# Computing only the two chosen experts of each token, sorted into chunks, in a two-layer block kernel

### Which function is being tuned?

```python
HID = [128, 256, 384, 512, 128, 256, 384, 512]
TOP_K = 2
h = x @ down_w + down_b                                   # 256 -> 128
logits = x @ router_w + router_b - COST_LAMBDA * cost
topv, topi = jax.lax.top_k(jax.nn.softmax(logits, axis=-1), TOP_K)
gate = jax.nn.softmax(topv, axis=-1)
out = jnp.zeros_like(h)
for k in range(TOP_K):
    mask = jax.nn.one_hot(topi[..., k], E, dtype=h.dtype)
    acc = jnp.zeros_like(h)
    for e, (w1, b1, w2, b2) in enumerate(expert_params):
        hm = h * mask[..., e:e + 1]
        acc = acc + (_gelu(_gelu(hm) @ w1 + b1) @ w2 + b2)
    out = out + acc * gate[..., k:k + 1]
out = out + 0.1 * (_gelu(_gelu(h) @ shared_w1 + shared_b1) @ shared_w2 + shared_b2)
out = out @ up_w + up_b
out = out + (_gelu(x) @ core_w + core_b)
```

### What does the change do?

The tokens of an FFN are sorted on the chip. The 1024 pairs of token and chosen expert get places in 15 chunks of 128; `CAP` gives each chunk as many hidden tiles as the largest expert that can fall in it needs, 47 in all. Ranks come from a matmul with a triangle of ones and some 20 small VectorE steps (`places`). GpSimd writes the token rows to their places in DRAM by 8 indirect DMAs, the rows are read back chunk by chunk and transposed, and the outputs go to DRAM and are fetched by 8 more indirect DMAs, after which VectorE weighs and adds them. The weights of each chunk are loaded from a table in DRAM by an index that SyncE reads, into a ring of 32 tiles. Router, shared expert and sorting of the next FFN (`DISPATCH`) stand among the expert slots of the current one (`TAIL`); the finish of the previous one stands in `HEAD`. The first FFN and the last have their dispatch alone. One PSUM bank, `F[3]`, serves every step of dispatch and finish. The shared expert is computed for all tokens as before.

```diff
-RING = 8
-
-SHARED = -1
-UNITS = [0, 1, SHARED, 3, 2, 4, 7, 5, 6]
-
...
+ORDER = sorted(range(NE), key=lambda e: TILES[e])
+CAP = [1, 1, 2, 2, 3, 3, 3] + [4] * 8
+NCH = len(CAP)
+PLACES = NCH * P
+AT = [sum(CAP[:c]) + (1 if c >= 7 else 0) for c in range(NCH)]
+NQ = (AT[-1] + CAP[-1]) // 4
+RING = 4
+WRING = 32
+WT = 2 * P + 1
+LOADS = [range(0, 7), range(7, 11), range(11, NCH)]
+SC = 10
 
 W_DOWN = 0
...
-        def walk(eng, attn0, ffn, attn1, start_ffn, setup_of=lambda y: iter(range(SETUP_SLOTS[y]))):
...
-            with eng.Fori(1, NBLK - 1) as i:
-                beside(attn0(i + 1), then(ffn(0, i, (3, i - 1), TAIL), ffn(1, i - 1, None, HEAD)), AHEAD0)
-                beside(attn1(i), then(ffn(1, i - 1, (1, i + 1), TAIL), ffn(0, i + 1, None, HEAD)), AHEAD1)
-            alone(ffn(0, NBLK - 1, (3, NBLK - 2), TAIL))
-            beside(attn1(NBLK - 1), ffn(1, NBLK - 2, None), LAST_AHEAD1)
-            start_ffn(3, NBLK - 1)
...
+            def middle(i):
+                a, b, c = Ffn(0, i, i * 2 - 1), Ffn(1, i - 1, i * 2), Ffn(0, i + 1, i * 2 + 1)
+                beside(attn0(i + 1), then(tail(a, b), head(b, a)), AHEAD0)
+                beside(attn1(i), then(tail(b, c), head(c, b)), AHEAD1)
+
+            beside(attn0(0), setup_of(), SETUP_AHEAD0)
+            n = Ffn(0, 0, 0)
+            alone(dispatch(n))
+            beside(attn0(1), then(head(n, None), tail(n, None), finish(n)), FIRST_AHEAD0)
+            n = Ffn(0, 1, 1)
+            beside(attn1(0), then(dispatch(n), head(n, None)), SETUP_AHEAD1)
+            with eng.Fori(1, stop) as i:
+                middle(i)
+            for i in range(stop, NBLK - 1):
+                middle(i)
+            a, b, c = (Ffn(y, blk, 2 * NBLK - 3 + k) for k, (y, blk) in enumerate(((0, NBLK - 1), (1, NBLK - 2), (1, NBLK - 1))))
+            alone(then(tail(a, b), head(b, a)))
+            beside(attn1(NBLK - 1), then(tail(b, None), finish(b)), LAST_AHEAD1)
+            alone(then(dispatch(c), head(c, None), tail(c, None), finish(c)))
 
+        places_in = [nc.dram_tensor(f"places_in{y}", [PLACES, L], F32, kind="Internal").ap() for y in range(2)]
+        places_out = [nc.dram_tensor(f"places_out{y}", [PLACES, L], F32, kind="Internal").ap() for y in range(2)]
...
+            def load_chunk(n, c):
+
+                e = sp.value_load(ids[0:1, c:c + 1], min_val=0, max_val=NE)
+                w = wt_col(n.y, c, 0)
+                k = max(k for k in range(3) if LOADS[k].start <= c)
+                sp.dma_start(wts[:, w:w + CAP[c] * WT],
+                             dram[f"wtab{n.y}"][bass.ds(e, 1), :, 0:CAP[c] * WT].rearrange("o p w -> (o p) w")
+                             ).then_inc(wts_in[k].sem, 16)
+
...
+                elif slot in ("xr0", "xr1", "xr2", "xr3"):
+                    n, k = following, int(slot[2])
+                    if k == 0:
+                        wait(*sent(n.s, 16 * 2 * B - 1))
+                    if k >= 2:
+                        wait(*xT_raw(n.s, k - 2))
+                    else:
+                        before(xT_raw, n.s, k + 2)
+                    sp.dma_start(xr[k % 2][:, 0:min(4, NCH - 4 * k), :], chunks_of(places_in[n.y], k)
+                                 ).then_inc(xr_in[k % 2].sem, 16)
+                elif slot[0] == "out":
+                    c = slot[1]
+                    if c % 4 == 3 or c == NCH - 1:
+                        k = c // 4
+                        wait(*oc_made(now.s, k))
+                        sp.dma_start(chunks_of(places_out[now.y], k), v3_(oc, 4)[:, 0:c % 4 + 1, :]
+                                     ).then_inc(oc_put.sem, 16)
...
+                        pool.sem_inc(stepped, 1)
+                    for k in range(2):
+                        pool.indirect_dma_start(
+                            places_in[n.y], bass.IndirectOffsetOnAxis(ap=place[n.y][:, k * B + b:k * B + b + 1], axis=0),
...
+                elif slot[0] == "fetch":
+                    n, b = previous, slot[1]
+                    if b == 0:
+                        pool.wait_ge(*oc_put(n.s, 16 * 4 - 1))
+                        pool.sem_inc(stepped, 1)
+                    for k in range(2):
+                        w = slice((2 * b + k) * L, (2 * b + k + 1) * L)
+                        pool.indirect_dma_start(
+                            back[:, w], None, places_out[n.y],
+                            bass.IndirectOffsetOnAxis(ap=place[n.y][:, k * B + b:k * B + b + 1], axis=0),
...
+                    for k, c, t in tiles_of(q):
+                        w = slice(k * P, (k + 1) * P)
+                        col = wt_col(n.y, c, t) + 2 * P
+                        last = act.activation(u[q % RING][:, w], F[q % 2][:, w], ACT.Gelu, bias=wts[:, col:col + 1])
+                    last.then_inc(u_made.sem, 1)
...
+            def places(n):
+
+                c = dve_d
+                by_size, by_number = "p (h s) -> p s h", "p (s h) -> p s h"
+                dve.wait_ge(*rank_raw(n.s))
+                c.step(dve, n.s, dve.tensor_copy(nk[:, :].rearrange(by_number, h=2),
+                                                 F[3][:, B * NE:(B + 1) * NE].rearrange(by_size, h=2)))
...
+                c.step(dve, n.s, dve.tensor_tensor(v3_(cmp, NCH), bc(first[:, :].unsqueeze(1), P, NCH, NE),
+                                                   bc(chunk_at[:, :].unsqueeze(2), P, NCH, NE), ALU.is_le))
+                dve.tensor_tensor(e3, v3_(F[3][:, 0:B * NE], B), bc(first_e[:, :].unsqueeze(1), P, B, NE), ALU.add)
+                c.step(dve, n.s, dve.tensor_reduce(ids_f[:, :], v3_(cmp, NCH), AX_X, ALU.add))
+                dve.tensor_copy(ids[:, :], ids_f[:, :])
+                c.step(dve, n.s, dve.tensor_tensor(v3_(p3w, 2), v3(picked, 2), bc(rt[0][:, :].unsqueeze(1), P, 2, B * NE),
+                                                   ALU.mult))
+                c.step(dve, n.s, dve.tensor_reduce(place_f[:, :], v3_(p3w, 2 * B), AX_X, ALU.add))
+                dve.tensor_scalar(place[n.y][:, :], place_f[:, :], float(PLACES - 1), None, ALU.add
+                                  ).then_inc(place_made.sem, 1)
+
...
-                            last = dve.scalar_tensor_tensor(fo[:, w], src[:, w], gates[:, r, e:e + 1],
-                                                            fo[:, w], ALU.mult, ALU.add)
...
+                elif slot == "combine":
+                    n, c = previous, dve_c
+                    dve.wait_ge(*back_in(n.s, 16 * 2 * B - 1))
+                    for b in range(B):
+                        w = slice(b * L, (b + 1) * L)
+                        c.step(dve, n.s, dve.scalar_tensor_tensor(
+                            fo[n.y][:, w], back[:, 2 * b * L:(2 * b + 1) * L], g2[n.y][:, b, 0:1], fo[n.y][:, w],
+                            ALU.mult, ALU.add))
+                        last = dve.scalar_tensor_tensor(
+                            fo[n.y][:, w], back[:, (2 * b + 1) * L:(2 * b + 2) * L], g2[n.y][:, b, 1:2], fo[n.y][:, w],
+                            ALU.mult, ALU.add)
+                    last.then_inc(fo_made.sem, 1)
...
-                            if j >= 2:
-                                pe.wait_ge(*u_made[y](blk, j - 2))
-                            c0 = hidden_w(j)
-                            pe.matmul(F[j % 2][:, :], w[:, c0:c0 + P], gl[:, :], start=True, stop=True
-                                      ).then_inc(hid_raw[y].sem, 1)
...
-                        for j in js:
-                            c0 = out_w(j)
-                            last = pe.matmul(F[2 + n % 2][:, t], u[j % RING][:, t], w[:, c0:c0 + L],
-                                             start=(j == js[0]), stop=(j == js[-1] and not shared))
...
+                    for c in range(min(4, NCH - 4 * k)):
+                        last = pe.transpose(F[3][:, c * P:(c + 1) * P], xr[k % 2][:, c, :], ident[:, :])
+                    last.then_inc(xT_raw.sem, 1)
...
+                    for k, c, t in tiles_of(q):
+                        if c % 4 == 0 and t == 0:
+                            pe.wait_ge(*xT_made(n.s, c // 4))
+                        for load, chunks in enumerate(LOADS):
+                            if c == chunks[0] and t == 0:
+                                pe.wait_ge(*wts_in[load](n.s, 16 * len(chunks) - 1))
+                        col = wt_col(n.y, c, t)
+                        last = pe.matmul(F[q % 2][:, k * P:(k + 1) * P], wts[:, col:col + P],
+                                         xT[c // 4 % 2][:, c % 4 * P:(c % 4 + 1) * P], start=True, stop=True)
+                    last.then_inc(hid_raw.sem, 1)
...
+                elif slot[0] == "out":
+                    n, c = now, slot[1]
+                    pe.wait_ge(*u_made(n.s, (AT[c] + CAP[c] - 1) // 4))
+                    if c % 4 == 0 and c:
+                        pe.wait_ge(*oc_made(n.s, c // 4 - 1))
+                    elif c == 0:
+                        wait_before(pe, oc_made, n.s, 3)
+                    for t in range(CAP[c]):
```

(149 more changed lines are left out.)

792 lines of the change are left out of this document (463 added, 329 removed).

### What did one profiled run look like?

One profiled execution on the slowest core, in us unless ns is written; L12 is line 12 of the kernel. 1 busy time (PEld: TensorE's weight loads), 2 busy tenths in 40 slices (PEclk: granted clock), 3 DMA queues, 4 the chain that ended last, 5 costly groups with the idle time before them and its releaser, 6 DMA issues.

```text
span 1909.8 us, 29432 instructions
## 1 busy us (share of the span) xinstructions
PE 1613.7 (84%) x10188; PEld 1156.1 (61%) x10188; DVE 1254.8 (66%) x3448; ACT 735.9 (39%) x1278; POOL 240.7 (13%) x358
## 2 busy tenths in 40 slices
PE   4676975698998989898998989898998989898868
PEld 3464663456765666566765666566765666666646
DVE  4784774458866787558765787558765787545542
ACT  0314411164343624343343624343343624335332
POOL 2140230002200130002200130002200030000000
PEclk8786997699998999989998999989998999989989
DMA  5120110001101111001101011001101021000010
GB/s 226 36 103 23 47 34 23 11 12 53 50 24 34 28 55 45 23 13 53 50 23 35 28 54 45 23 13 53 49 24 30 25 62 34 23 23 12 1 33 12
DMA packets 70276, 73.87 MB, mean 39 GB/s; under 512 B 4821, under 2 KB 63207, under 8 KB 69354
## 3 DMA queue, kind: packets, MB, share of 16 engines
q1 hardware_dynamic: 66666, 59.23, 9.7%
q0 software_dynamic: 3456, 12.58, 3.3%
HBM read 53.96 MB, written 5.26 MB: 31 GB/s over the span
## 4 chain that ended last, share of the span: by engine, by line
PE 59%; DVE 22%; ACT 10%; issue 7%; POOL 1%; DMA 0%; DVEq 0%; SPq 0%; ACTq 0%; POOLq 0%
PE F L1610 12%; PE F L1634 11%; PE A L1393 7%; PE F L1393 4%; PE A L1479 3%; PE F L1653 3%; DVE area_s L1080 3%; PE A L1535 2%; PE A L1544 2%; PE A L1553 2%; ACT hT L735 2%; PE F L1637 2%; ACT u_ring L866 1%; PE F L1666 1%; DVE xs L1138 1%
## 5 line engine op out<-in xcount | busy, mean ns | idle before, releaser
L1634 PEld LDWEIGHTS F<-ffn_w,u_ring 128*128 128x128 f32 x2688 | 340.3, 196 | 93.0 <-issue 59.2
L1634 PE MATMUL F<-ffn_w,u_ring 128*128 128x128 f32 x2688 | 363.2, 283 | 17.7 <-DVE rt L1235 10.8
L1610 PE MATMUL F<-gl,ffn_w 128*128 128x512 f32 x672 | 348.4, 645 | 32.6 <-ACT u_ring L866 21.6
L866 ACT ACTIVATE u_ring<-F,ffn_c 128x512 f32<-128x512 f32 x336 | 225.2, 689 | 191.7 <-PE F L1610 189.1
L1610 PEld LDWEIGHTS F<-gl,ffn_w 128*128 128x128 f32 x672 | 122.6, 204 | 162.1 <-issue 93.1
L1285 DVE SCALAR_TENSOR_TENSOR fo<-F,gates,fo 128x128 f32<-128x128 f32 x448 | 125.7, 343 | 94.7 <-PE F L1634 91.9
L1393 PE MATMUL A<-hT,w_in 128*128 128x128 f32 (+1 forms) x704 | 157.7, 374 | 0.0
L693 POOL DMA_DIRECT2D x<-x x24 | 21.0, 874 | 884.3 <-DVE x L1030 694.0
L1393 PEld LDWEIGHTS A<-hT,w_in 128*128 128x128 f32 x704 | 98.9, 200 | 37.8 <-issue 37.7
L1393 PE MATMUL A<-lin_w,hT 128*128 128x512 f32 (+1 forms) x256 | 90.0, 494 | 16.6 <-DVE ygq L1210 16.2
L794 ACT ACTIVATE ygq<-ygq 128x512 f32<-128x512 f32 x32 | 20.3, 633 | 170.7 <-DVE ygq L1114 170.7
(11 more groups left out here) (244 smaller groups left out, 2889.6 us busy)
## 6 DMA issues: line engine op xcount, KB each, us to landing
area_v<-decays SPq DMA_DIRECT2D x24, 512.0 KB, 3.8
x<-x POOLq DMA_DIRECT2D x24, 512.0 KB, 4.7
x<-gate_bias SPq DMA_DIRECT2D x21, 512.0 KB, 3.6
eb<-decays SPq DMA_DIRECT2D x64, 128.0 KB, 3.0
ffn_w<-in_ffn_w SPq DMA_DIRECT2D x2, 3208.0 KB, 16.6
x<-in_x SPq DMA_DIRECT2D x8, 512.0 KB, 4.5
ygq<-decays SPq DMA_DIRECT2D x8, 512.0 KB, 4.4
out<-x SPq DMA_DIRECT2D x8, 512.0 KB, 2.8
```

The lines of the kernel that those rows point to most:

```text
L866: act.activation(u[j % RING][:, :], F[j % 2][:, :], ACT.Gelu, bias=ffn_c[y][:, col:col + 1]).then_inc(u_made[y].sem, 1)
L1610: pe.matmul(F[j % 2][:, :], w[:, c0:c0 + P], gl[:, :], start=True, stop=True).then_inc(hid_raw[y].sem, 1)
L1634: last = pe.matmul(F[2 + n % 2][:, t], u[j % RING][:, t], w[:, c0:c0 + L], start=(j == js[0]), stop=(j == js[-1] and not shared))
```

### How fast was the old version?

| | |
|---|---|
| time, median of 2 runs | 1910.18 us (1910.05 to 1910.32) |
| the profiled execution's own time, and its span | 1911.56 us, 1909.8 us |
| TensorE (PE) busy | 1613.7 us, 84% |
| VectorE (DVE) busy | 1254.8 us, 66% |
| ScalarE (ACT) busy | 735.9 us, 39% |
| GpSimd (POOL) busy | 240.7 us, 13% |
| mean granted clock of TensorE | 0.931 |
| HBM traffic over the span | 59 MB, 31 GB/s |
| chain that ended last | PE 59%, DVE 22%, ACT 10%, issue 7% |

### What happened to the run time?

New time over old: 1.120, so slower.

The kernel takes 2141.48 us (2 runs, 2141.31 to 2141.65) against 1910.18 us before, a ratio of 1.120 (95% interval 1.117 to 1.123): 231 us slower. The profiled execution has a span of 2139.9 us.

A forecast was written before the change was run, and what follows sets the result against it. The prediction took the order of TensorE's work to bound the kernel: 1910 us, less 178 us of work, plus 60 us for both ends and 55 us of new waits, gives 1847 us; predicted 1850 us, between 1765 and 1960 us.

The forecast's parts named there:

- TensorE's work falls by 11 us per FFN: Expert matmuls: narrow tiles replace wide ones, transposes and ranking are added; net 11 us less per FFN, 178 us over 16.
- That this work bounds the kernel: Where the change acts, TensorE's order of work sets the time: busy 199.8 of 223 us per two-FFN pass, clock 0.96.
- 4 us of new waits per FFN: Inside the other fourteen FFNs, combine, turn and two up steps after the fetch add 4 us each, 55 us in all.
- VectorE's work "about even": On VectorE, the weighing is traded for small steps, with about even work.
- 60 us for the two ends: The two dispatches that stand alone and the last fetch give back an estimated 60 us.
- the estimate's parts: At the ends: eight sends about 12 us, read back 4 us, some twelve round trips over one PSUM bank about 20 us.
- Bandwidth holds: Expert weight loads: 6.2 MB per FFN take 32 us of a half pass of 111 us, so bandwidth suffices.
- The way to the other side: Ordered queues and the single bank cost TensorE 12 us per FFN; about 1960 us with ends; slower by over 2%: 0.28.

### Why was the prediction wrong?

The main cause: the sorted FFN has a long chain of dependent small steps, and in each stage TensorE waits for it with other work behind it in its fixed order. Its idle time grew from 296 to 609 us, and its mean granted clock fell from 0.93 to 0.85, which by the split of the two profiles costs 100 us more. With most of the expert matmuls left out as well (231 us at full clock) the kernel took 2160.0 us, no less than the 2141.5 us of the change itself; with the small VectorE steps of each FFN's norm left out (22 instructions, 4 us of VectorE's time) it took 2058.1 us. The forecast was 1850 us, between 1765 and 1960.

- **TensorE's work falls by 11 us per FFN: right.** Replacing 20 wide hidden tiles and 80 output matmuls by 47 and 47 narrow ones took 11.4 us of work at full clock off each stage of the middle and 182 us off the whole kernel (178 forecast), by TensorE's busy time at each level of the clock.
- **That this work bounds the kernel: right before, wrong after, and this is the step that failed.** The sum took the saving off the time one for one and put 4 us of new waits per FFN beside it. In the middle each stage has 17.3 us more of idle TensorE and loses 6.0 us more to the clock; the stage grew by 11.8 us where 7 us less were forecast. The waits were mis-sized because only the finish (fetch, combine, up) was counted; that part came out near the forecast, 2.9 us a stage for the combine. The largest new wait is at the head of the dispatch, 125.4 us in total for the normed rows (20.5 before), 8.8 us a stage in the middle. There the transposes of the FFN's norm stand 9 us ahead of those of the attention's norm (909.2 and 917.9 us), with 3.5 us of expert matmuls to cover the wait; in the kernel before they came some 32 us behind them. 54.9 us more go to the picked experts, which VectorE delivers late because the attention's convolution stands ahead of them in its order.
- **VectorE's work "about even": right as busy time, wrong as a cost of nothing.** Its busy time went from 1255 to 1205 us. But its steps were given no price as waits, and where they stand between two pieces of TensorE's work they have one. The norm's steps are in both kernels. In the kernel after, leaving them out took 64 us off VectorE's busy time and 83.4 us off the kernel; in the kernel before, TensorE waited for the same rows for 20.5 us in all, so that much of them was covered there. (They were not left out of the kernel before.)
- **The clock was left out of the sum.** It was read as 0.96 and taken as given. It fell with the change: in the middle from 0.97 to 0.88, 66 us over eleven stages, and for the whole kernel to 0.849, and on to 0.779 when most expert matmuls were left out. The Trainium skill, "TensorE: Matmul & The Clock Gate", section "Part 1: The HAM clock gate", says that the default state is throttled and activity releases the throttle; the runs here agree in the direction, 0.849 to 0.779 with 1005 matmuls less.
- **60 us for the two ends: too little.** The start grew by 26.6 us and the end by 73.6 us, though both also hold savings of work. The causes named were right: with the indirect DMAs and the weight loads left out, the ends are 71.6 us shorter and the middle only 10.1 us, and the wait for the combine in the middle stays at 33.8 us (32.0). A dispatch alone took 39 us, near the 36 us that the estimate's parts give, and behind the last matmul TensorE waited 18.2 us for store, fetch and combine. Not counted was the stretch ahead of the last attention stage, which holds one more stage of the middle and then FFN work without attention beside it; it grew from 139.6 to 176.4 us.
- **Bandwidth holds: right.** With the weights loaded only once the kernel took 2127.7 us, 0.6% less, for 93 MB less of traffic.
- **The way to the other side was named (queues, the single bank, 12 us of waits per FFN, 1960 us) and was too mild.** TensorE's idle time grew by 17 us per stage and the clock adds 6. Its parts do not come out alike either: the indirect sends and fetches and the chunk loads together were worth 82 us, of which 10 in the middle. That the single PSUM bank makes TensorE wait was not tried.
- **The jump back of the loop was not foreseen.** With the loop written out the kernel took 2108.9 us, 6.5 us less for each jump.

Covering the wait at the head was tried by order alone. With four more groups of expert matmuls ahead of the dispatch's first transposes, and missing further back, the wait for the normed rows fell from 125.4 to 70.2 us, but the kernel took 2181.7 us, 40 us more: the idle total stayed at 607 us, and TensorE was busy for 42 us more with the same matmuls. Why is open.

The three reductions (no indirect DMAs and fixed weights 82 us, no norm steps 83 us, loop written out 33 us) were not run together, so it is not shown that they add up; if they did, the kernel would be at about 1944 us, still above the one before. What holds the rest stays open.

### What carries over to other kernels?

Before taking work from a busy engine, count the chain of dependent steps that replaces it, from the moment its input is ready to the moment the next stage needs it, small steps of other engines included, and ask at each of its steps what the busy engine has ahead of the wait in its fixed order. An engine that is busy for nine tenths of a stage stays the bound only as long as enough of its work stands between the waits; when that work is what the change takes away, the saving turns into idle time, and a lower granted clock comes on top. A cheap test is to leave most of the work out, with an eye on the granted clock, which can fall and take back a part: if the time does not fall by more than that hides, the work is not the bound, and the next thing to shorten is the chain.

### What did the runs show of the hardware?

- **A loop's jump back cost up to 7 us.** VectorE stood 6.2 to 7.0 us and TensorE 2.7 to 3.0 us after each of the five jumps for nothing that the profile shows; in the kernel before, the gaps at this place were 2.6 to 2.8 us on VectorE and about 1 us on TensorE (0.9 to 1.4), which had a run of expert matmuls next in its order. Written out, the gap is gone. The Trainium skill, "Runtime: NRT & Kernel Launch", section "Instruction fetch mechanics", says that a taken branch to a target outside the current window forces a fetch by DMA before execution goes on; the gaps and the run without the loop agree with that, and the page counts 212 packets on its instruction queues with the loop and 159 without, though no row times a fetch.
- **An indirect DMA of 128 rows of 512 bytes holds GpSimd for 1.0 us (median 996 ns for a send, 1022 ns for a fetch), with 0.30 us between two.** Eight in a row took 10.3 us. VectorE, which waited for the last fetch, began 1.6 us after GpSimd was done with it, 2.65 us after it was begun. The Trainium skill, "DMA: Bandwidth & Descriptors", section "Anatomy of one DMA — SWDGE (gpsimd) path", gives about 2.0 us plus bytes over 436 GB/s for one DMA of this path; for 64 KB an estimate from that is 2.15 us, and the trace has 0.5 us more.
- **Less work on TensorE made the rest of it slower.** With 1005 matmuls less the mean granted clock went from 0.849 to 0.779, and TensorE's busy time fell by 134.5 us only, for 231 us of work taken out: it was busy at 1.2 GHz, the lower of the two levels, for 571 us in place of 394.
